# Row fetches freed from the tile loop, DMA issue split over two engines, and a rearranged last block in a DLRM interaction tower

## The chip, the cores and the metric

One core of a Trainium2 chip. TensorE (PE) multiplies matrices, and its weight loads (PEld) run beside it; VectorE (DVE) and ScalarE (ACT) work element by element; GpSimd (POOL) issues the indirect gathers; SyncE (SP) computes nothing and issues DMAs. The metric is the device time of one launch in microseconds (us), the median of several runs. Beside it there is one profiled execution, whose rows this document reads.

## The reference

```python
e = stack([tbl_f[ids[:, f]] for f in range(26)], axis=1)      # 2048 x 26 x 128
combined = concatenate([e, r_dense_x[:, None, :]], axis=1)    # 27 features of 128
z = einsum('bfd,bgd->bfg', combined, combined)[:, triu_i, triu_j]   # 351 products
h = concatenate([z, r_dense_x], axis=1)                       # 2048 x 479
h = maximum(h @ W_top1 + b_top1, 0.0)                         # 479 -> 512
h = maximum(h @ W_top2 + b_top2, 0.0)                         # 512 -> 256
y = h @ W_top3                                                # 256 -> 1
```

Everything is fp32. Eight of the tables have 1,000 rows, the others 1,000 to 125,000.

## The kernel before

The 2,048 samples are 16 tiles of 128, taken two at a time as 8 superblocks `s` = 0 to 7 with tiles `t` = 0 and 1; "(7, 1)" is the last tile.

**Where a feature comes from.** Eight features (`LOOKUPS`) are looked up on PE: DVE builds one-hot matrices from the ids (`build`, L950), PE multiplies them with the tables (`lookup_part`, L471). For that the ids of a superblock must lie spread over 125 partitions; SP's `spread_ids` loads them from a DRAM copy in two halves per superblock. For every third superblock (4 and 7 among them) a half takes two DMAs (L356), otherwise one (L353). The other 18 features are rows that POOL gathers with one indirect DMA per feature and tile (L424). The dense row is loaded by SP (`load_dense`, L330). For five tiles, `BY_ROW_TILES`, feature 9 is not gathered by POOL: SP loads the row addresses into registers and issues one 512-byte DMA per sample (`load_rows`, L380), 128 for a tile, in batches of `ROW_BATCH` = 16 with one register load instruction for each batch. Two buffers take turns, so the third and later tiles wait until the tile two before has been drained. `BATCHES` says how many batches SP sends between two steps of its loop over tiles; a step of that loop waits for a drain, loads a dense tile, sends three batches, and spreads half of the next ids.

**What a tile goes through.** PE transposes the gathered rows into PSUM (`rows_fill`, L516) in six groups: groups 0 to 2 wait for 12 gathers, group 3 holds feature 25 and the dense row, group 4 holds features 0, 3, 6, 9, group 5 feature 4. ACT copies them into `features` (`drain_rows`, L766). PE then forms the products of four samples at a time (`gram`, L545), eight steps `g` with a PSUM bank each; ACT copies each step's diagonal blocks out with four copies (`drain_gram`). DVE turns and packs them (`pack`: L957, L965), PE transposes the result (`z_fill`, L522), and two layers follow (`layer1` L568, `layer2` L582, `relu1` L830, `low_h1` L1000, `layer3` L1016 and L1019), interleaved by hand with the next tiles. In superblocks 0 to 6 the product steps alternate with the lookups for the next superblock, and the drain of step g must be done before step g + 2 starts.

**The last block.** Superblock 7 has nothing to look up. Its tile 0 goes through layer 1 in plain fp32 (`first_tile_layer1(n)`, L598, n = 0 to 3) between the fills of groups 3 to 5 of tile 1. Then come the eight product steps of tile (7, 1), over four banks (`last_gramp`), drained alternately by ACT (even g) and DVE (odd g, L1043). `tile_layer2(0, ...)` accumulates into `fillp[0]`, which also holds product steps, so it waits until every step is drained. `pack_last` turns and packs in three pieces (`PIECES`); each piece is transposed (`last_z_fill`, L607), copied by ACT, and multiplied (`last_layer1`, L614). `tile_layer2(1, ...)` (L626, L630), a bias addition on DVE (L1049) and a multiply with row sum (L1051) end the work.

Of the kernel before, what the change touches and what calls it, by code (L numbers as in the profile page):

```python
# [22 lines left out]
def dlrm_tower(nc, dense, ids, tables, w1, b1, w2, b2, w3, out):  # L23
# [37 lines left out]

    ROW_BATCH, ROW_BYTES = 16, 4 * D
    BY_ROW, BY_ROW_TILES = 9, [(2, 1), (3, 1), (5, 0), (6, 0), (7, 0)]
    BATCHES = [3] * 13 + [1]

# [53 lines left out]
    GP = 8  # L119
    QG = QUADS // GP  # L120
    GW, GC = 3 * FP + F, F - 1
    assert QG * 4 * GC <= 512
# [14 lines left out]
    with ctx:  # L137
# [155 lines left out]
        def spreads_until(s):  # L293
            return sum(1 + first_tile(u % RING) for u in range(1, s + 1))

        def last_tile(s, t):
            return s * 2 + t == TILES - 1
# [26 lines left out]
        def _(sp):  # L324
# [3 lines left out]

            def load_dense(t, tile):
                sp.dma_start(rows[:, t, DENSE_SLOT, :], dense_v[:, tile, :]).then_inc(dense_loaded[t], 16)  # L330

            for k, f in enumerate(ONEHOT):
                rows_v = tables[f].rearrange("(p k) d -> p k d", k=CH)
                if k == ROWS_PLACES:
                    sp.wait_ge(pads_zeroed[2], 1)
                elif k == NO - 1:
                    sp.wait_ge(grams_zeroed, 1)
                    sp.wait_ge(ones_made, 2)
                sp.dma_start(table_raw[k][0:RS], rows_v[0:RS]).then_inc(table_loaded[k], 16)
                sp.dma_start(table_raw[k][RS:RP], rows_v[RS:RP]).then_inc(table_loaded[k], 16)  # L340
                if k < 2:
                    load_dense(k, k)

# [3 lines left out]

            def spread_ids(u, half):

                sp.wait_ge(onehot_built, ((u - 1) * NO + (half + 1) * HALF) * 2)  # L350
                row = ids_dram[u * NT + half * HALF:u * NT + (half + 1) * HALF, :]
                if first_tile(u % RING) == 0:
                    sp.dma_start(ids_half_of(half), bass.AP(row.tensor, row.offset, [[0, RP], [SB, HALF], [1, SB]])).then_inc(ids_spread[half], 16)  # L353
                else:
                    for t in range(2):
                        sp.dma_start(ids_half_of(half)[:, :, (1 - t) * P:(2 - t) * P],  # L356
                                     bass.AP(row.tensor, row.offset + t * P, [[0, RP], [SB, HALF], [1, P]])).then_inc(ids_spread[half], 16)

            spread_ids(1, 0)
# [4 lines left out]
            spread_ids(1, 1)  # L364
            sp.dma_start(w1d[:, :], w1[PAIRS:PAIRS + D, :]).then_inc(weights_loaded, 16)
# [16 lines left out]

            batches = iter(range(len(BY_ROW_TILES) * (P // ROW_BATCH)))
            by_row_bytes = tables[BY_ROW].rearrange("v d -> (v d)").bitcast(u8)
            sp.wait_ge(row_ids_ready, 1)
            for s in range(1, SUPER):
                for t in range(2):

                    wait_drained(sp, s - 1, ROWT[t][-1])
                    load_dense(t, s * 2 + t)  # L390
                    if s == 1 and t == 1:
                        sp.wait_ge(w1z_lo_ready, ZC)
                        sp.dma_start(w2_raw, w2.rearrange("(c p) n -> p c n", p=P)).then_inc(w2_loaded, 16)
                        sp.dma_start(w3_rows, bass.AP(w3.tensor, w3.offset, [[0, P], [1, N2]])).then_inc(head_loaded, 16)
                        sp.dma_start(b2_rows, bass.AP(b2.tensor, b2.offset, [[0, P], [1, N2]])).then_inc(head_loaded, 16)
# [4 lines left out]
            assert next(batches, None) is None  # L400
            sp.wait_ge(y_ready, SUPER + 1)
# [38 lines left out]
        def _(pe):  # L440
# [178 lines left out]
            def tile_layer2(t, half):  # L619
                if t == 0 and half == 0:  # L620
                    pe.wait_ge(gram_drained_dve, GP // 2)
                    pe.wait_ge(gram_drained, (TILES - 1) * GP + GP // 2)
                pe.wait_ge(tile_h1_ready, t * 2 + half + 1)
                for c in (2 * half, 2 * half + 1):
                    for w in (w2_hi, w2_lo):
                        pe.matmul(tile_h2p[t], h1[:, c, t * P:(t + 1) * P], w[:, c, :],  # L626
                                  start=(c == 0 and w is w2_hi), stop=False)
# [19 lines left out]
            def superblock(s, phase):  # L647
# [21 lines left out]
                if not ahead:  # L669
# [94 lines left out]
        def _(act):  # L764
# [22 lines left out]

            def drain_gram(s, t, g):
# [4 lines left out]
                for j in range(4):  # L793
# [50 lines left out]
            def drain_grams(s, t, groups):  # L844
# [3 lines left out]
                for g in groups:  # L848
# [3 lines left out]
                    if s == 1 and t == 0 and g < 2:  # L852
                        high_w2(g)

            def superblock(s, phase):
                mlp = s > 0
                ahead = s < SUPER - 1
                after = (phase + 1) % RING
                if mlp:
# [6 lines left out]
                    relu1(s - 1, 1)  # L866
                drain_grams(s, 0, range(GP))
                if ahead:
                    drain_lookup(s + 1, after, 0)
                    drain_lookup(s + 1, after, 1)  # L870
                for g in range(4):
                    drain_rows(s, phase, 1, g)
# [54 lines left out]
        def _(dve):  # L927
# [54 lines left out]
            def pack_last():  # L982
                dve.wait_ge(gram_drained, (TILES - 1) * GP + GP // 2)
                dve.wait_ge(gram_drained_dve, GP // 2)
                dve.wait_ge(z_packed, TILES - 1)
# [51 lines left out]

            def drain_gram(g):
                dve.wait_ge(gram_filled, (TILES - 1) * GP + g + 1)
                for j in range(4):  # L1040
                    at = slice(FP * j, FP * j + F)
# [4 lines left out]
            def tile_layer3(t):  # L1046
                dve.wait_ge(y_ready, SUPER - 1 + t)
                dve.wait_ge(tile_h2_filled, t + 1)  # L1048
                dve.tensor_tensor(tile_h2p[t], tile_h2p[t], b2_rows, ALU.add).then_inc(tile_h2_ready, 1)  # L1049
                dve.wait_ge(tile_h2_ready, t + 1)  # L1050
                dve.scalar_tensor_tensor(tile_h2p[t], tile_h2p[t], 0.0, w3_rows, ALU.max, ALU.mult,  # L1051
                                         accum_out=y[:, TILES - 2 + t:TILES - 1 + t]).then_inc(y_ready, 1)

            def superblock(s):
# [3 lines left out]
                if not ahead:  # L1058
# [103 lines left out]
```

## Time and profile before

| | |
|---|---|
| device time, median of 3 runs | 384.65 us (384.38 to 385.39) |
| profiled execution: its own time | 385.44 us |
| profiled execution: its span | 383.3 us |
| granted TensorE clock, mean of the span | 0.987 |
| PE, PEld busy | 362.7 us (95%), 350.9 us (92%) |
| POOL busy | 273.1 us (71%) in 290 instructions |
| DVE, ACT busy | 253.6 us (66%), 237.1 us (62%) |

The span runs from the first to the last instruction of the profiled execution; what lies around it is 2.1 us. A busy share is a mean over the whole span; DMA-issuing instructions are not counted as busy, so a queue that issues without a break can look idle.

### The profile page before, as it was taken

The numbers are of one execution on the slowest core, as the hardware profiler recorded it, in microseconds if no ns is written. First come the engines' busy times: TensorE is split into PE (matmuls) and PEld (weight loads), VectorE is DVE, ScalarE is ACT, GpSimd is POOL, SyncE is SP. The second block draws the span as 40 slices with busy tenths as digits, with TensorE's granted clock in tenths as the row PEclk, the third lists the DMA queues.
The fourth block names the chain that finished last, engine by engine and source line by source line (L and its number), as shares of the span: only waits on it lengthen the run. The fifth ranks groups of instructions, "written<-read, shape, count | busy, mean of one in ns | idle before, by whom it ended". The sixth has DMA issues, their size and how long they took to land. (4 is left out here: it accounts for less than half of the span.)

```text
span 383.3 us, 10086 instructions
## 1 busy us (share of the span) xinstructions
PE 362.7 (95%) x3018; PEld 350.9 (92%) x3018; DVE 253.6 (66%) x1263; ACT 237.1 (62%) x697; POOL 273.1 (71%) x290
## 2 busy tenths in 40 slices
PE   5899989999998999999999999999999999999886
PEld 4878979999997999989999999989998999989786
DVE  7799867667776567657685667666684567751345
ACT  4455578766765566655667566656757557666551
POOL 5777777777777777777777777777777777777600
PEclk9599999999999999999999999999999999999999
DMA  7974522513231322313232322213141322211100
GB/s 201 237 167 130 126 57 60 162 56 83 59 91 51 83 60 64 83 51 93 58 84 59 81 60 67 77 56 90 52 91 52 90 58 59 56 50 56 49 3 1
DMA packets 22913, 30.29 MB, mean 79 GB/s; under 512 B 12195, under 2 KB 15851, under 8 KB 22859
## 3 DMA queue, kind: packets, MB, share of 16 engines
q0 software_dynamic: 9056, 18.56, 18.7%
q1 hardware_dynamic: 13803, 11.09, 10.8%
q8 instruction: 24, 0.39, 0.5%
q14 instruction: 30, 0.25, 0.2%
HBM read 29.59 MB, written 0.05 MB: 77 GB/s over the span
## 5 line engine op out<-in xcount | busy, mean ns | idle before, releaser
L424 POOL DMA_INDIRECT rows<-in_tbl,gather_ids x283 | 272.3, 962 | 88.4 <-issue 86.0
L950 DVE TENSOR_SCALAR onehot<-ids_all 125x128 fp32r<-125x128 f16 (+1 forms) x960 | 160.7, 253 | 43.2 <-PE lookp L471 39.7
L766 ACT ACTIVATE gram_sb<-gramp 27x104 f32<-27x104 f32 x488 | 121.6, 249 | 71.8 <-PE gramp L545 66.9
L545 PE MATMUL gramp<-features 128*123 128x104 f32 x992 | 122.7, 269 | 4.1 <-ACT features L766 4.1
L545 PEld LDWEIGHTS gramp<-features 128*123 128x123 f32 x992 | 116.1, 187 | 5.8 <-issue 5.8
L471 PE MATMUL lookp<-onehot,table_hi 125*128 125x256 f32 x512 | 91.8, 302 | 0.2
L471 PE MATMUL lookp<-onehot,table_lo 125*128 125x256 f32 x512 | 82.9, 285 | 0.0
L471 PEld LDWEIGHTS lookp<-onehot,table_hi 125*128 125x128 f32 x512 | 70.7, 193 | 2.1 <-DVE onehot L950 1.5
L471 PEld LDWEIGHTS lookp<-onehot,table_lo 125*128 125x128 f32 x512 | 71.4, 192 | 0.2
L957 DVE STREAM_TRANSPOSE gram_sb<-gram_sb 128x832 f32<-128x832 f32 (+2 forms) x18 | 17.1, 947 | 41.9 <-issue 30.0
L766 ACT ACTIVATE features<-fillp 128x512 f32<-128x512 f32 (+1 forms) x64 | 34.8, 549 | 7.6 <-PE fillp L516 7.6
L766 ACT ACTIVATE features<-gramp 128x512 f32<-128x512 f32 (+2 forms) x36 | 30.8, 855 | 10.6 <-PE gramp L516 5.6
L766 ACT ACTIVATE features<-lookp 128x512 f32<-128x512 f32 x32 | 26.1, 862 | 16.3 <-PE lookp L471 16.0
L516 PE MATMUL fillp<-ident,rows 128*128 128x128 f32 x176 | 29.9, 275 | 5.0 <-DMA rows<-in_tbl,gather_ids 4.8
L516 PEld LDWEIGHTS fillp<-ident,rows 128*128 128x128 f32 x176 | 21.1, 140 | 8.1 <-issue 5.3
L568 PE MATMUL mlpp<-zT_hi,w1z_hi 126*128 126x256 f32 (+1 forms) x84 | 24.9, 296 | 0.0
L830 ACT ACTIVATE h<-mlpp 128x512 fp32r<-128x512 f32 x14 | 8.4, 598 | 25.5 <-PE mlpp L568 25.5
L568 PE MATMUL mlpp<-zT_lo,w1z_hi 126*128 126x256 f32 (+1 forms) x84 | 23.5, 280 | 0.0
L568 PE MATMUL mlpp<-zT_hi,w1z_lo 126*128 126x256 f32 (+1 forms) x84 | 23.4, 279 | 0.0
L516 PE MATMUL gramp<-ident,rows 128*128 128x128 f32 x123 | 18.8, 274 | 0.8 <-DMA rows<-in_tbl,gather_ids 0.6
L582 PE MATMUL mlpp<-w_hi,h 128*128 128x256 f32 x56 | 18.0, 322 | 0.0
L965 DVE COPY scratch<-gram_sb 128x78 f32<-128x78 f32 (+2 forms) x144 | 16.6, 188 | 0.6
(106 smaller groups left out, 316.6 us busy)
## 6 DMA issues: line engine op xcount, KB each, us to landing
rows_by_row<-in_tbl SPq DMA_DIRECT2D x640, 0.5 KB
rows<-in_tbl,gather_ids POOLq DMA_INDIRECT x283, 2.5
ids_all<-ids_dram SPq DMA_DIRECT2D x8, 250.0 KB
features<-in_tbl SPq DMA_DIRECT2D x4, 448.0 KB
ids_all<-ids_dram SPq DMA_DIRECT2D x12, 125.0 KB
rows<-in_r_dense_x SPq DMA_DIRECT2D x16, 64.0 KB
rows<-in_tbl SPq DMA_DIRECT2D x2, 448.0 KB
stage<-in_W_top SPq DMA_DIRECT2D x1, 512.0 KB, 5.4
```

Source lines behind the costliest of these rows:

```text
L424: pool.indirect_dma_start(rows[:, t, SLOTS.index(f), :], None, tables[f], bass.IndirectOffsetOnAxis(ap=gather_ids[:, s * 2 + t, f:f + 1], ...
L471: last = pe.matmul(lookp[g % 2][:, j * SB:(j + 1) * SB], table[:, k, half * CH // 2 + c, :], onehot[:, m % HOTS, c, :], start=(n == 0 and ...
L516: last = pe.transpose(fillp[bank][:, j * D:(j + 1) * D], src, ident[:, :])
L545: last = pe.matmul(bank[0:GW, q * 4 * GC:(q + 1) * 4 * GC], quad.rearrange("d j f -> d (j f)")[:, 0:GW], quad[:, :, 0:GC], start=True, sto ...
L568: last = pe.matmul(units(n), w[z_rows(c), c, n * P:(n + 1) * P], zT[z_rows(c), c, :], start=False, stop=(c == ZC - 1 and w is w1z_lo), ski ...
L582: last = pe.matmul(mlpp[:, 0, t * N2:(t + 1) * N2], h[:, c, t * P:(t + 1) * P], w[:, c, :], start=(c == 0 and w is w2_hi and h is h1), sto ...
L766: return act.activation(o, i, ACT.Copy)
L830: act.activation(h1[:, 2 * half:2 * half + 2, :], mlpp[:, half, :].rearrange("p (n k) -> p n k", n=2), ACT.Relu).then_inc(h1_ready, 1)
L950: last = dve.tensor_scalar(onehot[:, m % HOTS, c, at], ids_all[0:RP, g, j, at], float(half * CH // 2 + c), None, ALU.is_equal)
L957: return dve.transpose(gramsT[:, :, :].rearrange("p g f -> p (g f)")[:, flat], grams[:, :, :].rearrange("p g q -> p (g q)")[:, flat])
L965: last = dve.tensor_copy(z[:, t, ZAT[b]:ZAT[b] + ZB * n].rearrange("p (r n) -> p r n", r=ZB), rows_b)
```

## The change

SP's loop over tiles is gone. After its opening work SP sends the rows of six tiles, all of them tiles 1 of a superblock, one batch of 32 rows after the other, held back only by the two buffers; after two batches it loads the second layer's weights and the head. ACT issues the dense loads and the spreads, between product drains: a dense load after the first two drains of a tile, a spread after the first four. POOL gathers feature 9 for tiles (5, 0), (6, 0), (7, 0) now, and no longer for (4, 1), (5, 1), (6, 1), (7, 1): 282 gathers for 283. In superblocks 1 to 6, the fills of groups 3, 4 and 5 of tile 1 each come ahead of one more half of layer 2.

In the last block the third quarter of tile 0's layer 1 comes ahead of the fill of group 5. Layer 2 of tile 0 goes to a bank that no product step uses, without waiting for the drains. Product steps 6 and 7 are drained by ACT and DVE together, two copies each. The low parts of `h1` for tile 0 are made ahead of DVE's drains, and ACT's second relu ahead of its own. The bias of tile 1's second layer becomes a matmul with the identity.

```diff
-    ROW_BATCH, ROW_BYTES = 16, 4 * D
-    BY_ROW, BY_ROW_TILES = 9, [(2, 1), (3, 1), (5, 0), (6, 0), (7, 0)]
-    BATCHES = [3] * 13 + [1]
+    ROW_BATCH, ROW_BYTES = 32, 4 * D
+    BY_ROW, BY_ROW_TILES = 9, [(2, 1), (3, 1), (4, 1), (5, 1), (6, 1), (7, 1)]
+    SECOND_WEIGHTS = 2
...
+    SHARED = (GP - 2, GP - 1)
+    LAST_DRAINS = (GP - len(SHARED)) // 2 + len(SHARED)
...
-        tile_h2p = [fillp[0][:, 0:N2], fillp[1][:, 0:N2]]
+        tile_h2p = [lookp[0][:, 2 * P:2 * P + N2], fillp[1][:, 0:N2]]
...
-            for s in range(1, SUPER):
-                for t in range(2):
-
-                    wait_drained(sp, s - 1, ROWT[t][-1])
-                    load_dense(t, s * 2 + t)
...
-                    for batch in itertools.islice(batches, BATCHES[2 * (s - 1) + t]):
-                        load_rows(batch)
-                    if s < SUPER - 1:
-                        spread_ids(s + 1, t)
+            for batch in range(len(BY_ROW_TILES) * (P // ROW_BATCH)):
+                if batch == SECOND_WEIGHTS:
+                    sp.wait_ge(w1z_lo_ready, ZC)
+                    sp.dma_start(w2_raw, w2.rearrange("(c p) n -> p c n", p=P)).then_inc(w2_loaded, 16)
...
+                load_rows(batch)
...
             def tile_layer2(t, half):
                 if t == 0 and half == 0:
-                    pe.wait_ge(gram_drained_dve, GP // 2)
-                    pe.wait_ge(gram_drained, (TILES - 1) * GP + GP // 2)
+                    pe.wait_ge(tile_h1_lo_ready, 2)
...
+            def last_bias():
+
+                pe.wait_ge(gram_drained_dve, LAST_DRAINS)
+                pe.wait_ge(gram_drained, (TILES - 1) * GP + LAST_DRAINS)
+                pe.wait_ge(head_loaded, 2 * 16)
+                pe.matmul(tile_h2p[1], ident[:, :], b2_rows, start=True, stop=False)
...
                     rows_fill(s, 1, 4)
+                    first_tile_layer1(2)
                     rows_fill(s, 1, 5)
-                    first_tile_layer1(2)
                     first_tile_layer1(3)
                     features_ready(s, 1)
                     gram(s, phase, 1, range(GP))
                     tile_layer2(0, 0)
+                    tile_layer2(0, 1)
                     last_z_fill(0)
-                    tile_layer2(0, 1)
+                    last_bias()
                     last_z_fill(1)
...
                 rows_fill(s, 1, 2)
+                rows_fill(s, 1, 3)
                 if mlp:
                     layer2(s - 1, 0, 1)
-                rows_fill(s, 1, 3)
+                rows_fill(s, 1, 4)
                 if mlp:
                     layer2(s - 1, 1, 0)
-                rows_fill(s, 1, 4)
                 rows_fill(s, 1, 5)
...
+            def next_dense(s, t):
+
+                wait_drained(act, s, ROWT[t][DENSE_GROUP])
+                load_dense(act, t, (s + 1) * 2 + t)
+
+            def next_ids(u, half):
+
+                if u == 2 and half == 0:
+                    act.wait_ge(ids_stored, 16)
+                spread_ids(act, u, half)
...
                 if ahead:
+                    drain_grams(s, 0, range(0, 2))
+                    next_dense(s, 0)
+                    drain_grams(s, 0, range(2, 4))
+                    if mlp:
+                        next_ids(s + 1, 1)
+                    drain_grams(s, 0, range(4, GP))
...
-                    drain_grams(s, 1, range(0, 6))
+                    drain_grams(s, 1, range(0, 2))
+                    next_dense(s, 1)
+                    drain_grams(s, 1, range(2, 4))
+                    if s + 2 < SUPER:
+                        next_ids(s + 2, 0)
+                    drain_grams(s, 1, range(4, 6))
...
-                    drain_grams(s, 1, range(0, GP, 2))
                     tile_relu1(0, 1)
+                    drain_grams(s, 1, range(0, SHARED[0], 2))
+                    for g in SHARED:
+                        drain_gram(s, 1, g, (0, 1))
...
-                dve.tensor_tensor(tile_h2p[t], tile_h2p[t], b2_rows, ALU.add).then_inc(tile_h2_ready, 1)
-                dve.wait_ge(tile_h2_ready, t + 1)
+                if t == 0:
+                    dve.tensor_tensor(tile_h2p[t], tile_h2p[t], b2_rows, ALU.add).then_inc(tile_h2_ready, 1)
+                    dve.wait_ge(tile_h2_ready, 1)
...
                     tile_low_h1(0, 0)
-                    for g in range(1, GP, 2):
+                    tile_low_h1(0, 1)
+                    for g in range(1, SHARED[0], 2):
                         drain_gram(g)
-                    tile_low_h1(0, 1)
+                    for g in SHARED:
+                        drain_gram(g, (2, 3))
                     pack_last()
```

## Rows read from the trace of the kernel before

**Rows 1.** The page, part 1: busy time, share and instructions of each engine.

```profile
PE 362.7 (95%) x3018; PEld 350.9 (92%) x3018; DVE 253.6 (66%) x1263; ACT 237.1 (62%) x697; POOL 273.1 (71%) x290
```

**Rows 2.** Waits over the span: us in total, times, longest us.

```profile
POOL rows L424 <- issue: 86.0, 282, 0.3
```

**Rows 3.** POOL's gathers: ns min/median/max, first and last start in us.

```profile
L424 POOL DMA_INDIRECT rows<-in_tbl,gather_ids x283: 940/945/1692, 4.0 to 361.4; - x142
```

**Rows 4.** PE's timeline: start us, us, what, idle before it and releaser.

```profile
208.69 0.30 PE L516 MATMUL fillp<-ident,rows 128*128 128x128 f32 x1 [0.31 <-DMA rows<-in_tbl,gather_ids]
...
234.24 1.94 PE L545 MATMUL gramp<-features 128*123 128x104 f32 x16 [0.38 <-ACT features L766]
...
341.07 0.30 PE L516 MATMUL fillp<-ident,rows 128*128 128x128 f32 x1 [0.53 <-DMA rows<-in_tbl,gather_ids]
...
356.68 0.63 PE L516 MATMUL fillp<-ident,rows 128*128 128x128 f32 x4 [0.47 <-DMA rows<-in_tbl,gather_ids]
```

**Rows 5.** SP's timeline of DMA issues: start us, us, what, count.

```profile
44.60 0.38 SPq L330 DMA_DIRECT2D rows<-in_r_dense_x  x1
...
67.93 1.98 SPq L395 DMA_DIRECT2D head<-in_b_top  x1
...
258.31 0.37 SPq L330 DMA_DIRECT2D rows<-in_r_dense_x  x1
260.02 18.59 SPq L380 DMA_DIRECT2D rows_by_row<-in_tbl  x48
...
325.68 5.09 SPq L380 DMA_DIRECT2D rows_by_row<-in_tbl  x16
```

**Rows 6.** SP's spreads: ns min/median/max, first and last start in us.

```profile
L356 SPq DMA_DIRECT2D ids_all<-ids_dram x12: 269/442/2356, 25.8 to 301.8; - x12
L353 SPq DMA_DIRECT2D ids_all<-ids_dram x8: 261/262/263, 65.2 to 258.0; - x8
```

**Rows 7.** ACT's timeline in superblock 4, tile 0: one product drain.

```profile
221.25 1.03 ACT L766 ACTIVATE gram_sb<-gramp 27x104 f32<-27x104 f32 x4 [0.78 <-PE gramp L545]
```

**Rows 8.** DVE's timeline in superblock 4: first use of a spread half.

```profile
229.84 0.48 DVE L941 TENSOR_SCALAR ids_all<-ids_all,minus_row 125x1024 f16<-125x1024 f16 x1
```

**Rows 9.** PE's timeline in the last block.

```profile
361.53 1.50 PE L598 MATMUL lookp<-features 127*128 127x128 f32 x12
362.87 0.60 PE L516 MATMUL gramp<-ident,rows 128*128 128x128 f32 x4
363.97 0.30 PE L516 MATMUL fillp<-ident,rows 128*128 128x128 f32 x1 [0.50 <-DMA rows<-in_tbl,gather_ids]
...
365.44 1.01 PE L545 MATMUL gramp<-features 128*123 128x104 f32 x8
...
373.65 0.39 PE L626 MATMUL fillp<-w_hi,h 128*128 128x256 f32 x1 [1.18 <-DVE gram_sb L1043]
...
376.67 0.27 PE L607 MATMUL gramp<-ident,scratch 128*126 128x128 f32 x1
```

**Rows 10.** ACT's timeline in the last block.

```profile
363.51 1.04 ACT L766 ACTIVATE features<-gramp 128x512 f32<-128x512 f32 x1 [2.31 <-PE gramp L516]
364.35 0.42 ACT L766 ACTIVATE features<-fillp 128x128 f32<-128x128 f32 x1
...
371.65 1.03 ACT L766 ACTIVATE gram_sb<-fillp 27x104 f32<-27x104 f32 x4 [0.69 <-PE fillp L545]
```

**Rows 11.** DVE's timeline in the last block.

```profile
372.51 1.09 DVE L1043 COPY gram_sb<-gramp 27x104 f32<-27x104 f32 x4 [0.63 <-PE gramp L545]
...
373.97 0.37 DVE L957 STREAM_TRANSPOSE gram_sb<-gram_sb 128x192 f32<-128x192 f32 x1
...
375.97 0.52 DVE L965 COPY scratch<-gram_sb 128x42 f32<-128x42 f32 x5
...
380.48 0.43 DVE L1049 TENSOR_TENSOR fillp<-fillp,head 128x256 f32<-128x256 f32 x1 [0.68 <-PE fillp L630]
380.95 0.43 DVE L1051 SCALAR_TENSOR_TENSOR fillp<-fillp,head 128x256 f32<-128x256 f32 x1
```

More of the change, by code:

```diff
@@ L294, in spreads_until, with spread_ids, load_dense @@
             return sum(1 + first_tile(u % RING) for u in range(1, s + 1))
+        def spread_ids(eng, u, half):
+            eng.wait_ge(onehot_built, ((u - 1) * NO + (half + 1) * HALF) * 2)
+            row = ids_dram[u * NT + half * HALF:u * NT + (half + 1) * HALF, :]
+            if first_tile(u % RING) == 0:
+                eng.dma_start(ids_half_of(half), bass.AP(row.tensor, row.offset, [[0, RP], [SB, HALF], [1, SB]])).then_inc(ids_spread[half], 16)
+            else:
+                for t in range(2):
+                    eng.dma_start(ids_half_of(half)[:, :, (1 - t) * P:(2 - t) * P],
+                                  bass.AP(row.tensor, row.offset + t * P, [[0, RP], [SB, HALF], [1, P]])).then_inc(ids_spread[half], 16)
+        def load_dense(eng, t, tile):
+            eng.dma_start(rows[:, t, DENSE_SLOT, :], dense_v[:, tile, :]).then_inc(dense_loaded[t], 16)
         def last_tile(s, t):
@@ L327, in _ @@
             sp.dma_start(gather_ids[:, :, :], ids_v).then_inc(gather_ids_loaded, 16)
-            def load_dense(t, tile):
-                sp.dma_start(rows[:, t, DENSE_SLOT, :], dense_v[:, tile, :]).then_inc(dense_loaded[t], 16)
             for k, f in enumerate(ONEHOT):
@@ L341, in _ @@
                 if k < 2:
-                    load_dense(k, k)
+                    load_dense(sp, k, k)
             sp.wait_ge(ids_ready, 1)
@@ L346, in _ @@
             sp.wait_ge(ids_stored, 16)
[L348 to L354, printed above, removed]
-                    for t in range(2):
-                        sp.dma_start(ids_half_of(half)[:, :, (1 - t) * P:(2 - t) * P],
-                                     bass.AP(row.tensor, row.offset + t * P, [[0, RP], [SB, HALF], [1, P]])).then_inc(ids_spread[half], 16)
-            spread_ids(1, 0)
+            spread_ids(sp, 1, 0)
             sp.wait_ge(w1z_zeroed, 2)
@@ L363, in _ @@
             sp.dma_start(w1z_raw[0][ZK:ZK + 1, :], b1.unsqueeze(0)).then_inc(w1z_loaded, 16)
-            spread_ids(1, 1)
+            spread_ids(sp, 1, 1)
             sp.dma_start(w1d[:, :], w1[PAIRS:PAIRS + D, :]).then_inc(weights_loaded, 16)
@@ L381, in load_rows @@
                                  by_row_bytes[bass.ds(place, ROW_BYTES)].unsqueeze(0)).then_inc(rows_by_row_loaded[n % 2], 16)
-            batches = iter(range(len(BY_ROW_TILES) * (P // ROW_BATCH)))
             by_row_bytes = tables[BY_ROW].rearrange("v d -> (v d)").bitcast(u8)
             sp.wait_ge(row_ids_ready, 1)
-            for s in range(1, SUPER):
-                for t in range(2):
-                    wait_drained(sp, s - 1, ROWT[t][-1])
-                    load_dense(t, s * 2 + t)
[L391 to L395, printed above, removed]
-                    for batch in itertools.islice(batches, BATCHES[2 * (s - 1) + t]):
-                        load_rows(batch)
-                    if s < SUPER - 1:
-                        spread_ids(s + 1, t)
-            assert next(batches, None) is None
+            for batch in range(len(BY_ROW_TILES) * (P // ROW_BATCH)):
+                if batch == SECOND_WEIGHTS:
+                    sp.wait_ge(w1z_lo_ready, ZC)
+                    sp.dma_start(w2_raw, w2.rearrange("(c p) n -> p c n", p=P)).then_inc(w2_loaded, 16)
+                    sp.dma_start(w3_rows, bass.AP(w3.tensor, w3.offset, [[0, P], [1, N2]])).then_inc(head_loaded, 16)
+                    sp.dma_start(b2_rows, bass.AP(b2.tensor, b2.offset, [[0, P], [1, N2]])).then_inc(head_loaded, 16)
+                load_rows(batch)
             sp.wait_ge(y_ready, SUPER + 1)
@@ L626, in tile_layer2 @@
                         pe.matmul(tile_h2p[t], h1[:, c, t * P:(t + 1) * P], w[:, c, :],
-                                  start=(c == 0 and w is w2_hi), stop=False)
+                                  start=(t == 0 and c == 0 and w is w2_hi), stop=False)
                 pe.wait_ge(tile_h1_lo_ready, t * 2 + half + 1)
@@ L786, in drain_rows, with drain_gram @@
                 last.then_inc(bank_drained[bank], 1)
-            def drain_gram(s, t, g):
+            def drain_gram(s, t, g, js=range(4)):
                 act.wait_ge(gram_filled, s * (2 * GP) + GP * t + g + 1)
@@ L792, in drain_gram @@
                     act.wait_ge(grams_zeroed, 1)
-                for j in range(4):
+                for j in js:
                     at = slice(FP * j, FP * j + F)
@@ L866, in superblock @@
                     relu1(s - 1, 1)
-                drain_grams(s, 0, range(GP))
                 if ahead:
+                    drain_grams(s, 0, range(0, 2))
[4 more added lines that the diff above has]
+                    drain_grams(s, 0, range(4, GP))
                     drain_lookup(s + 1, after, 0)
                     drain_lookup(s + 1, after, 1)
+                else:
+                    drain_grams(s, 0, range(GP))
                 for g in range(4):
@@ L982, in pack_last @@
             def pack_last():
-                dve.wait_ge(gram_drained, (TILES - 1) * GP + GP // 2)
-                dve.wait_ge(gram_drained_dve, GP // 2)
+                dve.wait_ge(gram_drained, (TILES - 1) * GP + LAST_DRAINS)
+                dve.wait_ge(gram_drained_dve, LAST_DRAINS)
                 dve.wait_ge(z_packed, TILES - 1)
@@ L1036, in join_w1z, with drain_gram @@
                 last.then_inc(w1z_joined, 1)
-            def drain_gram(g):
+            def drain_gram(g, js=range(4)):
                 dve.wait_ge(gram_filled, (TILES - 1) * GP + g + 1)
-                for j in range(4):
+                for j in js:
                     at = slice(FP * j, FP * j + F)
```

## Prediction, made before the changed kernel was run

> **What bounds the kernel now.** First the page: PE is busy 95% of the span [rows 1], which looks like a PE-bound kernel, but a busy share does not say what ends the waits. So next the waits of POOL, the engine with the next long row of equal work: it waited for nothing but its own issue, 0.3 us at a time, 282 times [rows 2]. Its gathers start at 4.0 us and the 283rd at 361.4 [rows 3], so one starts every 357.4 / 282 = 1.267 us. POOL never stops and nothing holds it. Then PE's timeline, where the reader should look for waits on gathered rows: PE waits for the last gather of tile 0 in superblocks 4 and 7 (0.31, 0.53 us) and for the twelfth gather of tile (7, 1) (0.47) [rows 4]. From 208.69 to 341.07 are three superblocks of 44.13 us; 35 gathers (36 less one sent row by row) at 1.245 us (the median 0.945 and 0.3 of issue) to 1.267 are 43.6 to 44.3. So POOL sets the pace, and PE is some 0.9 us per superblock faster: 0.53 of it shows as that wait, and 0.38 as a wait for ACT's drain of tile 1's fills [rows 4]. The last gather starts at 361.4 and lets its fill start at 363.97 [rows 9]: 2.6 us to land. After that comes a tail of 17.4 us in which no gather matters, and there PE, ACT and DVE take turns in a chain.
>
> **The steady part.** Take POOL's order. Up to the end of tile (5, 0), (6, 0) or (7, 0) the old and the new kernel leave out the same number of gathers (3, 4, 5); only tiles 1 of superblocks 4 to 7 end one gather sooner. PE waits for POOL at tiles 0. Those times stay: 341.07 and 356.68 are in both kernels. The reordered fills give ACT the fill of group 4 earlier by half of a second-layer call (0.7 us), which should remove the 0.38 us wait; it comes back as a longer wait at the next tile 0. I take 0, since POOL's pace hides it; without POOL's pace it would be worth 6 x 0.38 = 2.3 us.
>
> ACT's new issues are 14 dense loads of 0.37 us [rows 5], eight spreads of 0.26 us, and four pairs of 2 x 0.44 where the half is split; the longest single one took 2.36, behind 29 weight loads [rows 6]. Between two drains ACT has 0.78 us free [rows 7]. A step's drain must end before the step two later starts: twice the pitch of 1.81, less 1.01 of the step itself, less 1.03 of drain, leaves 1.6 us. So 0.37 and 0.26 vanish in the gap, 0.9 is caught up in the next, and even 2.36 would stall PE by only 0.8, inside the 0.9 that PE has to spare. What queues behind them on ACT is the next drain, and PE's step after next waits for that. I take 0. The spread of half 1 now leaves about 220.5 instead of 217.2, and DVE uses it at 229.84 [rows 8]; 9 us remain for a load of 250 KB, beside 2.6 for a gather. I take 0 there too.
>
> **Can SP keep up?** In the old kernel 48 rows take 18.59 us in three batches, and 1.34 us of register load and waiting stand ahead of the first (258.68 to 260.02) [rows 5]. The last batch of 16 took 5.09 us [rows 5], 0.318 per row; that leaves (18.59 - 15.27) / 2 = 1.66 for each of the two loads between. So a batch of 16 costs (18.59 + 1.34) / 3 = 6.64, of which 5.09 is rows and 1.55 load. For 32 rows no row shows the load. If it costs the same as for 16, a batch is 10.18 + 1.55 = 11.7; if it costs by the register, 10.18 + 3.1 = 13.3. One load instruction fetches them all, so part of it should be fixed: I take 12.3. The first batch starts at 44.6, where the dense load leaves [rows 5]; the weights and head take 2.9 more (the longest, 1.98, is in the rows). 24 batches end at 47.5 + 24 x 12.3 = 343 us, between 333 (held by the buffers at first) and 367. Tile (7, 1) needs its rows at 362.87 [rows 9], so they must leave by 360.3; a batch of 13.0 us is the limit. Earlier tiles have more room: (6, 1), due about 44 us sooner, is sent at 47.5 + 20 x 12.3 = 294. I take 0, and it costs nothing under POOL's gathers up to 13.0.
> The trace bounds a register at 1.66 / 16 = 0.1 us. The Trainium skill ("Runtime: NRT & Kernel Launch", instruction fetch mechanics) gives about 200 ns per register for a bulk register load. By that rule, an estimate from that page, 32 registers would be 6.4 us and a batch 16.6; the trace disagrees already for 16, where the rule makes 3.2 and the rows show at most 1.66.
>
> **The tail, three terms.**
> 1. *Start of the products.* Before: tile 0's first two quarters of layer 1 (361.53 to 362.87, 0.67 a quarter), fill of group 4 (0.46 until the next could go), a wait for the last gather until 363.97, then two quarters, and the products start at 365.44 [rows 9]. Now the last gather lands 1.25 us sooner (362.7) and a quarter lies in the wait: 362.87 + 0.46 + 0.67 = 364.0 for the fill of group 5, last quarter done at 364.8. ACT drains group 4 from 363.51 and group 5 from 364.35 to 364.77 in any case [rows 10]; with a hop of 0.2 to PE (the kind that ends the 0.38 wait) the products start at 365.0. Gain 0.44 (0.6 if PE alone decides). Before 361.53 nothing moves: that stretch hangs on the products of (7, 0), on ACT and on DVE, not on gathers.
> 2. *From the products' start G to the third piece.* Step 7 is filled at G + 7.07 (372.51 - 365.44 [rows 9, 11]), step 6 at G + 6.21 [rows 10]. Before, DVE drained step 7 in 1.09, made a low part of 0.42, and turned at 373.97 = G + 8.53 [rows 11]. Now each engine drains half of step 7 in half the time, 0.55, and the low parts are made ahead: the turn starts at G + 7.66. Gain 0.87. PE could not start layer 2 of tile 0 before 373.65 [rows 9]; free of that wait it does both halves (0.72 each) from G + 6.9 to G + 8.4, ahead of the first piece (turn + 0.82 = G + 8.48). The bias matmul of about 0.45 (128 columns in fp32 take 0.22) goes between the first and second piece, which lie 0.63 apart. So the third transposition follows DVE alone: before DVE's last copies ended at 375.97 + 0.52 = 376.49 and PE started at 376.67 [rows 9, 11], now PE starts at once, 0.14 better. Together 1.0.
> 3. *The end.* DVE's bias addition goes: 380.95 - 380.48 = 0.47 [rows 11]. Its matmul lies in PE's idle time; if it doesn't fit, it costs up to 0.45.
> Between the third piece and the last layer's end nothing changes.
> Sum: 0.44 + 1.0 + 0.47 = 1.9 us. The profiled execution, 385.44 us, goes to 383.5; its span 383.3 to 381.4. That execution lies 0.8 above the median shown, so I predict 384.65 - 1.9 = 382.7 us. From the bounds of the terms (0.44 to 0.6; 0.87 to 1.0; 0.02 to 0.47, and some 0.4 either way for POOL's long gathers) the likeliest case spans 382.0 to 383.7.
>
> **Rivals.**
> - *The last rows come late* (slower; chance 0.12). If a batch costs 13.3 us, SP ends at 367 and the rows are there at 369.3, 6.4 after they are due; the products start at 371.4, 6.0 late, less 1.5 of terms 2 and 3: 389 us. It makes the kernel slower from a batch of 13.1 us. For it: the load's price for 32 is unseen, and SP would send without a break. Against: it needs the price to be all per register, with every hiccup.
> - *ACT's issues stall PE* (slower; 0.07). If each split half costs ACT what w1d's load cost SP, 3.8 us, PE stalls 2.2 in each of four superblocks, 1.3 after its reserve: +5.2, less 1.9: 388 us. It begins to count at 2.5 us an issue (1.6 of lead and 0.9 of reserve). Against: that row stood behind 30 DMAs, while ACT's issues are 10 us apart.
> - *The tail gives nothing that can be told* (same; 0.13). Two engines reading one bank might slow each other, the bias matmul might push the second and third piece, and a drain might slip: 384.0 us or so. For it: terms 1 and 2 are each under a microsecond and rest on hops of 0.1 to 0.2.
> - *The steady part gains too* (0.05). If PE's 2.3 us came through: 380.4. Against: POOL's 282 waits of 0.3.
> - The forecast: 0.63.
>
> A change of 0.3%, 1.15 us, is about what a measurement here can tell from none. Faster by more than that: the forecast in all but its weakest part (0.62), the gain in the steady part (0.05), in all 0.67; same 0.15; slower 0.18. The range 381.8 to 385.5 leaves out the late rows and stalls, and the steady gain.
>
> **What would show it.** POOL: 282 gathers, the last starting near 360.1, still no waits. PE's wait at (7, 0) group 5 still ends near 341.1, and grows to about 0.9, while the 0.38 before tile 1's products goes. The products of (7, 1) start at 365.0, the first last turn at 372.65, the last multiply ends near 379.4. SP's last row leaves near 343. Wrong if SP's last row leaves after 360, if PE waits for ACT beside the new issues, or if POOL's last gather moves by anything other than one.

## The result: 1.8 us faster, where 1.9 was forecast

The changed kernel takes 383.11 us (median of 6 runs, 382.48 to 383.45) against 384.95 for the kernel before in the same comparison (6 runs); the ratio is 0.9956, 95% interval 0.9939 to 0.9973, so 1.0 to 2.3 us faster. The forecast was 382.7, within 381.8 to 385.5. The profiled execution took 382.98 us with a span of 381.1.

Not all of it lies within the span. In the 71 executions of the kernel before that were timed beside the experiments, time less span is 2.1 us on average (2.12 to 2.15 on each chip); in the six of the new kernel it is 1.85. So about 0.3 us of the gain lies around the span, where the forecast had none, and some 1.5 us within it.

The page, part 1, and the waits of GpSimd and TensorE (us in total, times, longest), to read beside [rows 1, 2]:

```profile
PE 362.8 (95%) x3020; PEld 350.8 (92%) x3020; DVE 254.2 (67%) x1262; ACT 237.3 (62%) x697; POOL 270.9 (71%) x289
```

```profile
POOL rows L417 <- issue: 85.7, 281, 0.3
...
PE gramp L509 <- DMA rows<-in_tbl,gather_ids: 3.9, 6, 1.3
PE fillp L509 <- DMA rows<-in_tbl,gather_ids: 3.9, 6, 0.8
...
PE gramp L538 <- ACT features L766: 1.8, 2, 1.1
```

The same waits of TensorE in the kernel before:

```profile
PE fillp L516 <- DMA rows<-in_tbl,gather_ids: 4.8, 9, 0.7
PE gramp L545 <- ACT features L766: 4.1, 8, 1.1
...
PE gramp L516 <- DMA rows<-in_tbl,gather_ids: 0.6, 1, 0.6
```

GpSimd still waits for nothing. TensorE's work is the same 363 us. It waits 2.3 us less for ScalarE (1.8 against 4.1) and 2.4 us more for gathers (7.8 in all, against 4.8 and 0.6).

GpSimd's gathers, as in [rows 3]:

```profile
L417 POOL DMA_INDIRECT rows<-in_tbl,gather_ids x282: 940/944/1696, 4.2 to 359.1; - x141
```

SyncE's timeline (start us, us, what, count), as in [rows 5]:

```profile
44.78 23.48 SPq L382 DMA_DIRECT2D rows_by_row<-in_tbl  x64
...
69.31 0.75 SPq L392 DMA_DIRECT2D head<-in_b_top  x1
72.36 279.11 SPq L382 DMA_DIRECT2D rows_by_row<-in_tbl  x704
```

The last row leaves at 351.5, and a batch takes 12.8 us. The register loads have rows of their own (ns min/median/max, first and last start), here in the kernel before with 16 registers and in the new one with 32:

```profile
L375 SPq TENSOR_LOAD <-row_ids x40: 1147/1238/1377, 45.0 to 324.4; - x40
```

```profile
L377 SPq TENSOR_LOAD <-row_ids x24: 2112/2160/2295, 42.5 to 338.6; - x24
```

From the last row of a batch to the first of the next it takes 2.3 us, 2.16 of them the load. The other 10.5 are the rows, where 32 at 0.318 would be 10.2: about one row in 62 comes 0.65 us after the one before it instead of 0.32.

ScalarE's timeline in superblock 4, where it now issues (ACTq):

```profile
214.70 1.03 ACT L766 ACTIVATE gram_sb<-gramp 27x104 f32<-27x104 f32 x4 [0.31 <-PE gramp L538]
215.51 0.36 ACTq L310 DMA_DIRECT2D rows<-in_r_dense_x  x1
215.75 1.03 ACT L766 ACTIVATE gram_sb<-gramp 27x104 f32<-27x104 f32 x4
217.31 1.03 ACT L766 ACTIVATE gram_sb<-gramp 27x104 f32<-27x104 f32 x4 [0.53 <-PE gramp L538]
```

The issue lies between drains, and after the next drain ScalarE is idle for 0.53: the cover named in the prediction is there.

TensorE's timeline in the last block, as in [rows 4, 9]:

```profile
340.37 0.30 PE L509 MATMUL fillp<-ident,rows 128*128 128x128 f32 x1 [0.62 <-DMA rows<-in_tbl,gather_ids]
...
354.53 1.00 PE L538 MATMUL gramp<-features 128*123 128x104 f32 x8
...
356.32 0.63 PE L509 MATMUL fillp<-ident,rows 128*128 128x128 f32 x4 [0.79 <-DMA rows<-in_tbl,gather_ids]
...
360.99 1.58 PE L591 MATMUL lookp<-features 127*128 127x128 f32 x12
...
364.57 1.08 PE L538 MATMUL gramp<-features 128*123 128x104 f32 x8
...
371.44 0.37 PE L618 MATMUL lookp<-w_hi,h 128*128 128x256 f32 x1
...
373.34 0.60 PE L632 MATMUL fillp<-head,ident 128*128 128x256 f32 x2
373.82 0.33 PE L600 MATMUL gramp<-ident,scratch 128*126 128x128 f32 x1
...
374.92 0.33 PE L600 MATMUL gramp<-ident,scratch 128*126 128x128 f32 x1
```

VectorE's, as in [rows 11]:

```profile
371.70 0.55 DVE L1068 COPY gram_sb<-gramp 27x104 f32<-27x104 f32 x2
372.34 0.38 DVE L982 STREAM_TRANSPOSE gram_sb<-gram_sb 128x192 f32<-128x192 f32 x1
...
378.78 0.43 DVE L1077 SCALAR_TENSOR_TENSOR fillp<-fillp,head 128x256 f32<-128x256 f32 x1 [0.68 <-PE fillp L622]
```

One execution differs from another by a microsecond in when GpSimd's gathers land, so the tail is read in stretches of its own. F is the first quarter of layer 1, G the start of tile (7, 1)'s products, T the first turn, Z the third piece's transposition, E the start of VectorE's last multiply:

| us | F to G | G to T | T to Z | Z to E |
|---|---|---|---|---|
| before | 3.91 | 8.53 | 2.70 | 4.28 |
| after | 3.58 | 7.77 | 2.58 | 3.86 |
| gain | 0.33 | 0.76 | 0.12 | 0.42 |
| forecast | 0.44 | 0.87 | 0.14 | 0.47 |

That is 1.63 us in the last block. The rest of the difference of these two spans (2.2) came ahead of F: tile (7, 0)'s fill of group 5 came at 340.37 instead of 341.07. Each column is read from one profile of each kernel; G to T, T to Z and Z to E came out within 0.02 us in every other profile with the same last block.

TensorE's granted clock is not what sets the two profiles apart. In the profile before it was at its lower level (1.2 GHz) from 7.9 to 18.2 us, which is why its mean is 0.987, and in the new one it was not. But of 34 timed executions of the kernel before, the 15 with a mean clock under 0.995 took 384.3 us on average, and so did the others (384.4).

### The profile page after: what moved, and what is told of

The parts are those of the page before. It is cut to its first block and busy times, and to the rows that moved or that the text cites. A ratio compares the mean times of both kernels' runs of the same rounds, so it can differ in the third digit from the quotient of the medians.

```text
span 381.1 us, 10329 instructions
## 1 busy us (share of the span) xinstructions
PE 362.8 (95%) x3020; PEld 350.8 (92%) x3020; DVE 254.2 (67%) x1262; ACT 237.3 (62%) x697; POOL 270.9 (71%) x289
## 5 line engine op out<-in xcount | busy, mean ns | idle before, releaser
L766 ACT ACTIVATE features<-fillp 128x512 f32<-128x512 f32 (+1 forms) x64 | 33.7, 546 | 6.0 <-PE fillp L509 6.0
L509 PE MATMUL fillp<-ident,rows 128*128 128x128 f32 x176 | 28.9, 275 | 4.0 <-DMA rows<-in_tbl,gather_ids 3.9
L509 PEld LDWEIGHTS gramp<-ident,rows 128*128 128x128 f32 x122 | 14.0, 140 | 5.6 <-issue 5.2
```

What stands on the lines that cost most here:

```text
L509: last = pe.transpose(fillp[bank][:, j * D:(j + 1) * D], src, ident[:, :])
L766: return act.activation(o, i, ACT.Copy)
```

## Experiments

All times are ratios to the kernel before, timed on the same chip. A difference of medians under half a microsecond is not told apart, and where a step is that small its own stretch in the profile is read.

**The last block alone** (all edits of the last block put into the kernel before; SyncE, GpSimd and ScalarE issue as before).

> The kernel before with the last block of the new kernel alone; SyncE, GpSimd and ScalarE issue as before. My theory (the gain is the tail's three terms, and one gather less hides behind the moved quarter of layer 1): the last gather lands near 364.0 where PE now arrives, so nearly all of it stays: 1.7 to 1.9 us faster than before, the products of the last tile start near 365.0. Rival (the first term needs the missing gather): 1.4 us, and PE waits 0.3 us or more for the last gather.

Measured: 0.9967 (0.9952 to 0.9981), 1.3 us faster, 0.7 to 1.9. TensorE's timeline:

```profile
362.33 1.57 PE L600 MATMUL lookp<-features 127*128 127x128 f32 x12
...
364.86 0.27 PE L518 MATMUL fillp<-ident,rows 128*128 128x128 f32 x1
...
365.93 1.08 PE L547 MATMUL gramp<-features 128*123 128x104 f32 x8
```

F to G is 3.60, and there is no wait for the last gather ahead of the fill of group 5 (364.86). The time itself lies nearer the rival's 1.4 than my 1.7 to 1.9, but the stretches do not differ from the new kernel's, so the rival's mechanism is out; the interval holds both numbers. Time less span is 2.13 us here, as in the kernel before: all of this gain lies within the span.

**Everything but the last block.**

> The new SyncE, ScalarE and GpSimd issue and the new order of fills, with the old last block. My theory: only the wait for the last gather (0.50 us) goes, so 0.4 to 0.6 us faster than before. Rival (the steady part gains by itself): 1 us or more. Rival (the new issues cost something that the tail covers in the whole change): no faster, or slower.

Measured: 0.9997 (0.9986 to 1.0009), 384.44 us: no faster, at most 0.5. The new division of issue, the six tiles and the reordered fills gain nothing that the times can tell. In its profile F to G is 3.52, so the 0.50 us wait did go; the profiled execution (383.33) was the fastest of the twelve. The interval just reaches my 0.4 to 0.6 us; the rival's 1 us is out. Time less span is 1.84 us here, against 2.12 in the 29 executions of the kernel before on the same chip, so 0.3 us does come from these edits, around the span. Within the span the twelve are no shorter than those 29 (382.5 against 382.4 on average), with an uncertainty of about 0.4 us, in which the 0.4 of F to G can hide. Which of the edits shortens the stretch around the span was not tested.

**The moved quarter of layer 1 put back.**

```diff
                     rows_fill(s, 1, 4)
-                    first_tile_layer1(2)
                     rows_fill(s, 1, 5)
+                    first_tile_layer1(2)
```

> The new kernel with the third quarter of tile 0's layer 1 behind the fill of group 5 again. My theory, after seeing the profile of the kernel with the old last block: with one gather less there is no wait left to fill, so from the first quarter to the start of the products it takes 3.5 to 3.6 us as in the new kernel (3.58; 3.91 in the kernel before). Rival (the moved quarter is what brought the first term): 3.9 us.

Measured: 0.9966 (0.9950 to 0.9981), and in TensorE's timeline:

```profile
361.29 1.50 PE L591 MATMUL lookp<-features 127*128 127x128 f32 x12
...
364.80 1.08 PE L538 MATMUL gramp<-features 128*123 128x104 f32 x8
```

3.51 us, as my theory had it. With the last-block-only kernel (3.60) this shows that the gather left out and the moved quarter are two ways to the same 0.3 to 0.4 us; either suffices and together they bring no more.

**The two shared drains taken apart** (`SHARED = ()`, `LAST_DRAINS` = 4).

> The new kernel with product steps 6 and 7 of the last tile drained by one engine each, as before. Read in its profile from the start of the last tile's products to the third piece's transposition: 10.35 us in the new kernel. My theory: the turn starts 0.45 to 0.55 us later, 10.8 to 10.9 us. Rival (two engines in one bank gained nothing): 10.4.

Measured: 0.9979 (0.9961 to 0.9997).

```profile
373.30 0.38 DVE L982 STREAM_TRANSPOSE gram_sb<-gram_sb 128x192 f32<-128x192 f32 x1
```

```profile
364.98 1.08 PE L538 MATMUL gramp<-features 128*123 128x104 f32 x8
...
374.13 0.33 PE L600 MATMUL gramp<-ident,scratch 128*126 128x128 f32 x1 [0.60 <-DVE scratch L990]
...
375.88 0.33 PE L600 MATMUL gramp<-ident,scratch 128*126 128x128 f32 x1
```

G to T is 8.32, 0.55 more, and G to Z 10.90 against 10.35. The whole of it reaches the end (Z to E is 3.86, as before): TensorE now stands waiting for VectorE's first piece. The theory's 0.45 to 0.55 holds, and the rival, that two engines in one bank gain nothing, is out.

**The second bias back on VectorE.**

```diff
-                if t == 0:
-                    dve.tensor_tensor(...)
-                    dve.wait_ge(tile_h2_ready, 1)
+                dve.tensor_tensor(...)
+                dve.wait_ge(tile_h2_ready, t + 1)
...
-                pe.matmul(tile_h2p[1], ident[:, :], b2_rows, start=True, stop=False)
```

> The new kernel with tile 1's second bias added by VectorE again. My theory: from the third piece's transposition to VectorE's last row sum 0.47 us more than the 4.29 us of the new kernel, and the stretch before it unchanged or 0.05 shorter. Rival (the bias matmul had cost PE what it saved): the whole stretch from the products to the end no longer.

Measured: 0.9973 (0.9958 to 0.9989). TensorE's third piece and VectorE's end:

```profile
375.54 0.31 PE L600 MATMUL gramp<-ident,scratch 128*126 128x128 f32 x1
```

```profile
380.19 0.14 DVE L1074 DVE_READ_ACCUMULATOR fillp<-fillp,head 128x1 f32 x1
```

From Z to the read of the last row sum 4.65 us against 4.21, from G to it 15.03 against 14.56: 0.47. G to Z is 10.38, not shorter; the matmul was free.

**Batches of 16 rows.**

```diff
-    ROW_BATCH, ROW_BYTES = 32, 4 * D
+    ROW_BATCH, ROW_BYTES = 16, 4 * D
...
-    SECOND_WEIGHTS = 2
+    SECOND_WEIGHTS = 4
```

> The new kernel with batches of 16 rows in place of 32, one register load for each 16. My theory: 48 batches of 6.64 us end near 366 us, the last tile's rows land near 368.5, 6 us after they are due; the products start near 370.5 and the kernel takes 388 to 389 us, 3 to 4 us more than before. Rival (the load is cheaper in an unbroken row of batches, or rows land with room): within 1 us of the new kernel.

Measured: 0.9984 (0.9970 to 0.9998), 383.75 us: my expectation was wrong by 5 us, and the rival (within 1 us of the new kernel) fits. SyncE's timeline:

```profile
43.61 25.24 SPq L382 DMA_DIRECT2D rows_by_row<-in_tbl  x64
...
71.68 289.49 SPq L382 DMA_DIRECT2D rows_by_row<-in_tbl  x704
```

and what TensorE waited for at these rows (us, times):

```profile
  DMA rows_by_row<-in_tbl: 0.2, 1
```

The last row left at 361.2, not 366: SyncE began 2.3 us and passed the weights 1.4 us sooner than I had put it, and a batch is 6.61. It was transposed at 362.17, so it landed within 1.0 us, where I had charged 2.5 from the gathers. The wait of 0.2 shows that this kernel stands at the limit. The loads' own row:

```profile
L377 SPq TENSOR_LOAD <-row_ids x48: 1156/1245/1361, 42.3 to 354.4; - x48
```

A load of 16 takes 1.245 us, one of 32 takes 2.16: near 0.33 fixed and 0.057 for each register.

**Fills in the old order**, superblocks 1 to 6, in the new kernel.

> The new kernel with the fills of tile 1 in superblocks 1 to 6 in the old order. My theory: within 0.5 us of the new kernel; the 0.38 waits for ScalarE are back and the waits for gathers at tile 0 are shorter by as much. Rival (the order carries part of the gain): 1 us or more slower than the new kernel.

Measured: 0.9946 (0.9926 to 0.9966), 383.08 us: no different. TensorE's waits for ScalarE ahead of the products are back (4.2 us in 8 waits, against 1.8 in 2), and its waits for gathers fell from 7.8 to 6.0.

**Fewer gathers**, with the new and with the old order of fills. Both leave feature 6 ungathered after superblock 0, so their output is computed from other rows and is wrong; the runs serve for the time alone.

```diff
-    ... if f != NF and not by_row(s, t, f)]
+    ... if f != NF and not by_row(s, t, f) and not (f == 6 and s > 0)]
```

> The new kernel, but GpSimd does not gather feature 6 after superblock 0 (the tiles keep its first rows, so this leaves 14 of 282 gathers out). My theory (GpSimd sets the pace of the steady part and TensorE is about 1 us a superblock faster): the waits for gathered rows, 7.8 us in the profile of the new kernel, all but vanish, and the kernel takes 375.5 to 377.5 us. Rival (another engine stands right behind GpSimd): less than 3 us gained.

> The same 14 gathers left out, with the fills of tile 1 in the old order. My theory (the new order is worth 0.38 us a superblock, hidden under GpSimd's pace): 1.5 to 2.5 us slower than the kernel with the 14 gathers left out and the new order, and the wait of 0.38 for ScalarE ahead of each tile 1's products is back. Rival (the order is worth nothing even then): within 0.5 us.

Measured: 0.9707 (0.9679 to 0.9735), 373.76 us, and 0.9795 (0.9771 to 0.9820), 377.06 us. With the new order:

```profile
PE gramp L509 <- DMA rows<-in_tbl,gather_ids: 0.5, 1, 0.5
```

TensorE is busy for 44.00 of the 44 us from 164 to 208. So GpSimd held back 9.3 us, of which 7.8 stand as waits; the other 1.5 are in no wait row, and the kernel came out below my 375.5 to 377.5. The order of the fills is then worth 3.3 us, more than my 1.5 to 2.5 and than the 2.4 of its wait rows (4.2 against 1.8), and 0 under GpSimd's pace. Its share is real and hidden, as forecast, but both sizes were put too low.

**More VectorE work beside the gathers.**

```diff
                 build(s + 1, 0)
+                if s > 1:
+                    dve.tensor_tensor(stage[:, :, :], w2_hi[:, :, :], w2_lo[:, :, :], ALU.add)
                 build(s + 1, 1)
+                if s > 1:
+                    dve.tensor_tensor(stage[:, :, :], w2_hi[:, :, :], w2_lo[:, :, :], ALU.add)
```

> The new kernel with two more additions on VectorE in each of superblocks 2 to 6, 128 x 1024 fp32 from SBUF to SBUF, 1.2 us each, into a buffer that nothing reads any more. GpSimd's few long gathers (1.2 to 1.7 us instead of 0.94) lie in the profiles where VectorE does such work (36, 65.7, 88.7, 342 us). Theory 1 (such work holds GpSimd up): most of the ten lengthen a gather by 0.3 to 0.5 us, GpSimd's last gather starts 3 to 5 us later and the kernel takes 386 to 388 us. Theory 2 (chance; VectorE is only 67% busy and has room): within 0.7 us of the new kernel.

Measured: 1.0106 (1.0059 to 1.0152), 388.0 us, 5 us slower than the new kernel. VectorE and GpSimd in superblock 2:

```profile
121.77 1.23 DVE L1104 TENSOR_TENSOR stage<-w_hi,w_lo 128x1024 f32<-128x1024 f32 x1
```

```profile
121.07 0.94 POOL L417 DMA_INDIRECT rows<-in_tbl,gather_ids  x1 [0.30 <-issue]
122.32 1.50 POOL L417 DMA_INDIRECT rows<-in_tbl,gather_ids  x1 [0.30 <-issue]
124.12 0.94 POOL L417 DMA_INDIRECT rows<-in_tbl,gather_ids  x1 [0.30 <-issue]
```

The gather that begins 0.55 us after VectorE's addition takes 0.55 longer; the one that began before it does not. Nine of the ten additions stretched a gather, by 0.15 to 1.34 us and 4.9 together; all but the longest ended 0.8 us after the addition did. The last gather starts at 362.6, 3.5 later than in the new kernel's profile. The tenth (at 218.53) began 0.03 us ahead of a gather, which took 0.95, while the addition took 1.28 instead of 1.23. The time is at the upper end of theory 1, and theory 2 is out.

The Trainium skill ("SBUF — State Buffer", SBUF: two separate sides) calls the port pair that GpSimd and VectorE share an exclusive lock: whoever starts first holds it for its whole instruction, and a VectorE instruction with two SBUF inputs takes part only against a GpSimd instruction that reads SBUF. The gathers read their row numbers from SBUF (`gather_ids`), and a stretched gather agrees with it. The other direction does not: additions that began 0.29 to 0.70 us into a gather took 1.23 us like the rest. That it is this lock was not tested apart.

From tile (7, 0)'s fill of group 5 to its last product step there are another 1.5 us (343.70 to 359.38, against 340.37 to 354.53), and they come from TensorE's clock (two rows of its timeline, then stretches of 1 us; busy us of PE, PEld, DVE, ACT, POOL, then granted clock, DMA share, GB/s):

```profile
342.41 0.63 PE L509 MATMUL gramp<-ident,rows 128*128 128x128 f32 x4 [1.96 <-DMA rows<-in_tbl,gather_ids]
343.70 0.45 PE L509 MATMUL fillp<-ident,rows 128*128 128x128 f32 x1 [0.66 <-DMA rows<-in_tbl,gather_ids]
```

```profile
342.00:343.00 1.00, 0.59 (x4) 0.42 (x4) 0.99 (x2) 0.00 (x0) 0.69 (x2) 1.00 0.22 62
343.00:344.00 1.00, 0.34 (x3) 0.33 (x3) 0.91 (x2) 0.93 (x1) 0.70 (x2) 0.77 0.02 6
344.00:345.00 1.00, 1.00 (x4) 0.82 (x4) 0.00 (x0) 0.52 (x2) 0.77 (x1) 0.50 0.31 84
345.00:346.00 1.00, 1.00 (x5) 0.82 (x4) 0.00 (x0) 0.00 (x0) 0.93 (x1) 0.50 0.26 67
```

After waits of 1.96 and 0.66 us for gathers, with four matmuls between, the granted clock stood at 0.50 (1.2 instead of 2.4 GHz) for some 3 us, which costs 1.5 us of work at the higher clock. Neither profile of the main pair shows that here.

**Two tries at a better kernel.** In the first, SyncE sends feature 21, which belongs to the first twelve gathers of a tile, and the dense part that waits for the row sums moves behind two quarters of layer 1. In the second, tile (7, 0)'s last drain is shared as well.

```diff
-    BY_ROW, BY_ROW_TILES = 9, ...
+    BY_ROW, BY_ROW_TILES = 21, ...
...
-                    next_layer1(s - 1)
-                    tile_dense(phase, 1, 0)
                     first_tile_layer1(0)
                     first_tile_layer1(1)
+                    next_layer1(s - 1)
+                    tile_dense(phase, 1, 0)
```

> The new kernel with SyncE sending feature 21 (group 2) instead of feature 9 (group 4), and the dense part of tile 1 that waits for the row sums moved behind two quarters of layer 1 in the last block. My theory: the first fills of the last tile wait for 11 gathers instead of 12, so the wait that ended at 356.3 goes (0.8 us of idle in the new kernel), and the start of the products comes 0.6 to 0.8 us sooner: 382.3 us. Rival 1 (the rows now come late: SyncE's last row left at 351.5, due at 353): no gain or slower. Rival 2 (the chain over VectorE and ScalarE from the products of tile (7, 0) sets the start): under 0.2 us.

> The kernel in which SyncE sends feature 21, with the last product step of tile (7, 0) also drained by ScalarE and VectorE together. My theory: in that kernel the last tile hangs on the chain drain, turn, pack, transpose, copy from the products of tile (7, 0), where TensorE waited 0.67 us for ScalarE's copy; half a drain less takes 0.5 us off: from tile (7, 0)'s last product step to the start of tile (7, 1)'s 9.6 us instead of 10.1, and 382.6 us. Rival (TensorE's own order is the limit): 10.0 us, no gain.

Measured: 0.9966 (0.9953 to 0.9980), 383.19 us, and 0.9956 (0.9936 to 0.9975), 382.61 us. In the first the wait for gathers at tile (7, 1)'s first fill is gone and a wait for ScalarE's copy stands in its place:

```profile
355.35 1.00 PE L538 MATMUL gramp<-features 128*123 128x104 f32 x8
...
361.44 1.58 PE L591 MATMUL lookp<-features 127*128 127x128 f32 x12 [0.67 <-ACT features L766]
...
365.46 1.07 PE L538 MATMUL gramp<-features 128*123 128x104 f32 x8
```

From tile (7, 0)'s last product step to G it takes 10.11 us (10.04 in the new kernel). So my 0.6 to 0.8 us did not come, and rival 2 holds: the chain over VectorE and ScalarE sets the start. With the shared drain it is 363.22 - 353.62 = 9.60, as expected, and the 0.5 us is in the profile; the times do not tell this kernel from the new one.

## Why the prediction held, and where its steps missed

By the medians the gain is 1.84 us (1.7 by the ratio) where 1.9 was forecast, closer than the parts came out. The last block, which was to bring all of it, brought 1.6 in the profiles, and 0.3 came from around the span, which the forecast had unchanged. That the two make up for each other is luck.

- *GpSimd sets the pace of the steady part, so nothing there counts.* Shown: 14 gathers fewer give 9.3 us, while the order of the fills gives 0 with all gathers and 3.3 without those. The kernel with everything but the last block is no faster within its span. TensorE's wait at (7, 0), forecast to grow to 0.9, grew from 0.53 to 0.62 in the one profile.
- *ScalarE's issues are free.* The rows show them in the gaps (medians 0.28 to 0.45 us, longest 0.91), and no wait of TensorE beside them. They were not timed by themselves.
- *SyncE keeps up.* Right in outcome. A batch is 12.8 us, not 12.3, and the last row left at 351.5, not 343. The load of 32 registers was sized well: 2.1 us were charged, and its row shows 2.16. What was too small is the rows: 0.318 each was read from a stretch of 16 without one of the slow ones, and with them a batch of 32 takes 10.5, not 10.2; the rest is 0.15 us of steps around the load. The 1.66 us that the prediction read for a load of 16 was in truth 1.24, the load's own row, with such slow rows and steps in it. The first load and the weights cost less than charged, and rows land in 1.0 us, not 2.5. By the run at the limit the last row must leave by about 361. The Trainium skill's 200 ns a register ("Runtime: NRT & Kernel Launch", instruction fetch mechanics) gives a batch of 16.6 us, an estimate from that page; the trace disagrees, with 0.07 us a register (2.16 us for 32, loaded from SBUF).
- *Term 1, the start of the products: forecast 0.44, measured 0.33.* The step that failed is the one that credits the moved quarter: it and the missing gather are substitutes. That nothing moves ahead of F held for the reason given, VectorE's and ScalarE's chain from tile (7, 0)'s products: taking away TensorE's wait at 356.3 gave nothing, shortening the chain gave 0.5 in its stretch.
- *Term 2: forecast 1.0, measured 0.88.* The turn starts at G + 7.77, not 7.66: step 7 starts to be drained at G + 7.13 and 0.09 of hop follow the drain. Of the term, 0.55 is the sharing. Without it the turn still starts 0.21 sooner than in the kernel before (G + 8.32 against 8.53), and 0.12 lies behind the turn. No run tests the moved low part, the moved relu or the other bank for tile 0's layer 2 by itself.
- *Term 3: forecast 0.47, measured 0.42 to 0.47*, and its matmul free.
- *GpSimd's last gather at 360.1:* it started at 359.1, 2.3 us sooner than before and not the 1.25 of one gather. By its letter this is one of the signs of being wrong that the prediction named. Gathers over 1.0 us added 3.7 us to the median's pace in the new kernel's profile and 4.6 in the old one's, and anything from 2.5 to 4.6 in the other profiles with the same VectorE work. The extra microsecond is scatter of that kind, not the change.
- *The parts and the whole.* The last-block kernel gained 1.3 us, all within the span, and the other edits 0.3 around it. By its stretches the last block accounts for 1.6; whether it is 1.3 or 1.6 lies within the scatter.

## What to carry to other kernels

When an engine never waits and its work is evenly spaced to the end, an edit elsewhere pays only behind its last instruction: look for the tail first. Compare the time less the span as well as the span: a change of 0.3 us there is in no row. Two edits that fill the same wait are worth one of them. A queue's time per item is best taken from an unbroken stretch, long enough to hold its slow items; the time of an instruction that has a row of its own from that row; and the landing time from its own kind of transfer, not from a neighbour's.

## What the runs showed of the hardware

A register load on SyncE from SBUF took 1.245 us for 16 registers and 2.16 for 32 (medians), so one load of 32 saved an eighth of the time of two loads of 16. Row transfers of 512 bytes left SyncE every 0.32 us, about one in 62 of them 0.33 later. The last one in the kernel with batches of 16 was used 1.0 us after it left.

A gather by GpSimd that begins 0.15 us or more into a large SBUF-to-SBUF addition of VectorE is stretched, in eight of nine cases until 0.8 us after the addition's end. In the kernel before, the gather of 1.49 us at 88.69 lies under such an addition (1.23 us from 88.14). In the new kernel the same addition began at 88.63 and the gather at 88.65, and the gather took 0.95. So where a gather and such an addition fall within a few tenths of a microsecond decides half a microsecond of that gather. It is not only such additions: in the kernel before, a gather of 1.24 us from 141.96 ends 0.8 us after a subtraction on the fp16 ids (0.48 us from 141.90), and one of 1.43 us from 65.70 ends 0.8 us after one half of `w1z_lo` (0.68 us from 65.63). No run varied these.
